# A rebuilt first stage, and weight loads moved behind a barrier, in a two-layer gated attention kernel

**Profiler page.** One profiled execution on the slowest core, in us unless ns is written; L12 is line 12 of the kernel. 1 busy time (PEld: TensorE's weight loads), 2 busy tenths in 40 slices (PEclk: granted clock), 3 DMA queues, 4 the chain that ended last, 5 costly groups with the idle time before them and its releaser, 6 DMA issues. The chain is left out here.

```text
span 563.7 us, 9519 instructions
## 1 busy us (share of the span) xinstructions
PE 488.6 (87%) x2970; PEld 432.4 (77%) x2970; DVE 405.4 (72%) x799; ACT 322.2 (57%) x690; POOL 252.2 (45%) x218
## 2 busy tenths in 40 slices
PE   3989999999999879679997954888567999999996
PEld 3968999999999769568885623777545888888885
DVE  3687878778888587648894353899649778787776
ACT  2466666666666434557762643667436656566652
POOL 2005555555555324635552740887422253355410
PEclk9998999999999965969997986899869999999999
DMA  8003000000000040125522784333000433322101
GB/s 258 29 1 95 2 1 3 1 0 0 0 0 0 5 146 28 49 78 166 172 73 65 222 236 148 91 91 90 1 1 1 134 93 95 93 93 75 50 8 37
DMA packets 48774, 38.45 MB, mean 68 GB/s; under 512 B 4069, under 2 KB 41509, under 8 KB 48741
## 3 DMA queue, kind: packets, MB, share of 16 engines
q1 hardware_dynamic: 42157, 33.06, 19.4%
q10 hardware_dynamic: 5560, 2.89, 2.0%
q0 software_dynamic: 1024, 2.10, 1.2%
HBM read 28.76 MB, written 9.27 MB: 67 GB/s over the span
## 5 line engine op out<-in xcount | busy, mean ns | idle before, releaser
L406 POOL TENSOR_TENSOR sb_weights<-sb_weights,sb_rden 128x616 f32<-128x616 f32 x64 | 77.7, 1214 | 67.1 <-DVE sb_rden L507 67.1
L1719 DVE TENSOR_TENSOR sb_fhidden<-sb_fsilu,ps_all 128x512 f32<-128x512 f32 x64 | 43.8, 685 | 31.4 <-ACT sb_fsilu L1649 28.6
L1527 POOL TENSOR_TENSOR sb_fws_lo<-sb_expert_w,sb_fws_hi 128x512 fp32r<-128x512 f32 x22 | 33.8, 1538 | 65.9 <-ACT sb_fws_hi L1524 65.1
L494 DVE TENSOR_REDUCE sb_neg_max<-ps_all 128x1 f32<-128x616 f32 x64 | 51.1, 799 | 12.2 <-PE ps_all L80 11.6
L1649 ACT ACTIVATE sb_fsilu<-ps_all 128x512 f32<-128x512 f32 x64 | 38.1, 597 | 34.1 <-PE ps_all L80 33.2
L482 ACT ACTIVATE sb_weights<-ps_all,sb_neg_max 128x616 f32<-128x616 f32 x64 | 50.5, 788 | 6.0 <-DVE sb_neg_max L494 5.9
L78 PE MATMUL ps_all<-sb_xn2T_hi,sb_fws_hi 128*128 128x512 f32 x128 | 51.1, 399 | 2.6 <-DVE sb_fhidden L1719 2.6
L1706 DVE TENSOR_TENSOR sb_fhid_lo<-sb_fhidden,sb_fhid_hi 128x512 fp32r<-128x512 f32 x64 | 52.7, 824 | 0.8 <-ACT sb_fhid_hi L1637 0.7
L79 PE MATMUL ps_all<-sb_xn2T_lo,sb_fws_hi 128*128 128x512 f32 x128 | 50.2, 392 | 0.0
L80 PE MATMUL ps_all<-sb_xn2T_hi,sb_fws_lo 128*128 128x512 f32 x128 | 50.1, 392 | 0.0
L1637 ACT CAST sb_fhid_hi<-sb_fhidden 128x512 fp32r<-128x512 f32 x64 | 39.5, 617 | 14.4 <-DVE sb_fhidden L1719 14.3
(11 more groups left out here) (294 smaller groups left out, 1588.4 us busy)
## 6 DMA issues: line engine op xcount, KB each, us to landing
sb_expert_w<-in_L_ffn_W_dram SPq DMA_DIRECT2D x24, 256.0 KB, 3.4
values<-sb_vstage SPq DMA_DIRECT2D x16, 308.0 KB
sb_vraw<-values SPq DMA_DIRECT2D x8, 576.0 KB, 4.2
sb_spread<-mix SPq DMA_DIRECT2D x8, 512.0 KB, 4.2
sb_expert_w<-in_L_ffn_w_gate_dram SPq DMA_DIRECT2D x8, 256.0 KB, 4.3
sb_expert_w<-in_L_ffn_w_up_dram SPq DMA_DIRECT2D x8, 256.0 KB, 4.5
sb_expert_w<-in_L_ffn_w_down_dram SPq DMA_DIRECT2D x8, 256.0 KB, 5.1
expert_in<-sb_zeros SPq DMA_DIRECT2D x8, 160.0 KB, 8.8
```

The lines of the kernel that those rows point to most:

```text
L406: pool.tensor_tensor(w, w, rden[:, u % 4:u % 4 + 1].to_broadcast([P, KEYS]), ALU.mult).then_inc(norm_done, 1)
L494: dve.tensor_reduce(neg_max[:, s % 2:s % 2 + 1], scores(s), AX.XY, ALU.max, negate=True).then_inc(max_done, 1)
L1719: dve.tensor_tensor(hidden[u % 2][:], silu[u % 2][:], up_bank(u, 1), ALU.mult).then_inc(mult_done, 1)
```

**Timings so far.**

| what | value |
|---|---|
| median of three runs (lowest, highest) | 565.59 us (562.44, 567.62) |
| profiled execution: its own time, its span | 565.44 us, 563.7 us |
| granted TensorE clock, mean | 0.929 |
| TensorE, VectorE, ScalarE, GpSimd busy | 87%, 72%, 57%, 45% |
| `prepare0`: last low part written | 41.7 us |
| first scores of `attention0` | 42.05 us |
| first scores of `attention1` | 343.15 us |

**Task.**

```python
x = x + tanh(g_xattn[0]) * L0_xattn(layernorm(x), ctx_768, Wq, Wk, Wv, Wout, bout)   # 8 heads of 128, keys of all batches
x = x + tanh(g_ffn[0])   * L0_ffn(layernorm(x), Wr, W1, W3, W2)                      # top-2 of 8 experts, capacity
x = x + tanh(g_xattn[1]) * L1_xattn(layernorm(x), ctx_768, Wq, Wk, Wv, Wo, bo)       # 16 heads of 64, 77 keys each
x = x + tanh(g_ffn[1])   * L1_ffn(layernorm(x), ...)                                 # 8 experts, all of them
```

**Patch.** In `prepare0` the jobs are put in another order: Wq, Wk, context, qk, Wv, four keys, vo, rows, four keys, values. Wq and Wk are now the first loads of their queues, Wv and the small loads go to SyncE's queue. TensorE does 14, 8 and 4 matmuls on a tile of zeros, into the slot of the job that follows, ahead of the jobs Wq, qk and the first key. The rows are scaled by GpSimd instead of VectorE, the row statistics come after Wk's low part, and ScalarE does one Tanh on constants at the start. `attention0` clears the first stage's semaphores on GpSimd. In `combine` SyncE no longer loads six weights of the last stage, nor waits for its stores; `attention1` does both on SyncE, the store waits ahead of the loads that need them.

```diff
-        CTX, WQ, WK, WV, QK, VO, XN = range(7)
-        K0 = 7
-        V0 = K0 + H0
+        WQ, WK, CTX, QK, WV = range(5)
+        KEY = [5, 6, 7, 8, 11, 12, 13, 14]
+        VO, XN = 9, 10
+        V0 = 15
         JOBS = V0 + KT
+        WARM = {WQ: 14, QK: 8, KEY[0]: 4}
...
         def _(sp):
+            sp.dma_start(wq[:], io["L0_xattn_Wq"]).then_inc(loaded["wq"], 16)
             sp.dma_start(ctx_rows[:, 0:KT - 1, :],
                          io["ctx"][0:(KT - 1) * P, :].rearrange("(t p) c -> p t c", p=P)).then_inc(loaded["ctx"], 16)
             sp.dma_start(ctx_rows[0:KLAST, KT - 1, :], io["ctx"][(KT - 1) * P:KEYS, :]).then_inc(loaded["ctx"], 16)
-            sp.dma_start(wq[:], io["L0_xattn_Wq"]).then_inc(loaded["wq"], 16)
-            sp.dma_start(wk[:], io["L0_xattn_Wk"]).then_inc(loaded["wk"], 16)
-
-            sp.wait_ge(zero_done, 1)
+            sp.dma_start(wv[:], io["L0_xattn_Wv"]).then_inc(loaded["wv"], 16)
+            sp.dma_start(g.bias0[:], io["L0_xattn_bout"].partition_broadcast(P)).then_inc(loaded["small"], 16)
...
         def _(act):
+            act.dma_start(wk[:], io["L0_xattn_Wk"]).then_inc(loaded["wk"], 16)
             act.dma_start(g.x[:], io["x"].rearrange("(t p) d -> p t d", p=P)).then_inc(loaded["x"], 16)
-            act.dma_start(wv[:], io["L0_xattn_Wv"]).then_inc(loaded["wv"], 16)
             act.dma_start(wout[:], io["L0_xattn_Wout"].rearrange("(h p) d -> p h d", p=P)).then_inc(loaded["wout"], 16)
...
+            act.wait_ge(zero_done, 2)
+            act.activation(table[:], g.minus_half[:], ACT.Tanh)
...
+            pool.wait_ge(rstd_done, 1)
+            for t in range(TT):
+                pool.tensor_scalar(xn[:, t, :], g.x[:, t, :], moments[:, t, 0:1], rstd[:, t:t + 1],
+                                   ALU.subtract, ALU.mult).then_inc(xn_done, 1)
...
+            dve.memset(warm[:], 0.0).then_inc(warm_done, 1)
             for j in range(JOBS):
-                if j == WV:
-                    dve.wait_ge(rstd_done, 1)
-                    layernorm_apply(dve, g.x, moments, rstd, xn, xn_done)
-                if j == QK:
+                if j == CTX:
+                    dve.wait_ge(loaded["x"], 16)
+                    layernorm_stats(dve, step, g.x, stats, moments)
+                    layernorm_variance(dve, moments, var_eps).then_inc(var_done, 1)
+                if j == KEY[0]:
                     dve.wait_ge(wout_hi, 1)
                     dve.tensor_tensor(wout_s.lo, wout[:], f32(wout_s.hi), ALU.subtract).then_inc(wout_lo, 1)
...
-            pe.wait_ge(ident_done, 2)
+            pe.wait_ge(warm_done, 1)
             for j in range(JOBS):
                 ps = slot(j)
                 wait(pe, lo_done, j - 3)
+                for _ in range(WARM.get(j, 0)):
+                    pe.matmul(ps[:, 0:BANK], warm[:, 0:P], warm[:], start=True, stop=True)
+                if j == 0:
+                    pe.wait_ge(ident_done, 2)
...
 def attention0(core, g, io):
...
         def _(pool):
+            for spent in g.spent:
+                pool.sem_clear(spent)
...
 def combine(core, g, io):
...
-            for i in range(2):
-                load_expert(sp, io, LAYER1_EXPERTS, i, g.expert_w[i], g.expert1_w_loaded[i])
-            for i in range(4):
-                sp.wait_ge(stored[i], 16 * JOBS // 4)
...
 def attention1(core, g, io):
...
                     b = turn * 2 + i
+                    for odd in range(2):
+                        sp.wait_ge(g.values_stored[2 * i + odd], (turn + 1) * 16)
                     sp.wait_ge(v_lo, b - 1)
                     load_values(sp, g, b, i)
 
+            for i in range(2):
+                load_expert(sp, io, LAYER1_EXPERTS, i, g.expert_w[i], g.expert1_w_loaded[i])
             turns(step, sp)
```

More of the change, by code:

```diff
@@ L86, in __init__ @@
     def __init__(self, nc, stack):
-        self.nc, self.stack = nc, stack
+        self.nc, self.stack, self.sems = nc, stack, []
     def scope(self, stack):
@@ L98, in sem @@
     def sem(self, name):
-        return self.stack.enter_context(self.nc.semaphore(name))
+        self.sems.append(self.stack.enter_context(self.nc.semaphore(name)))
+        return self.sems[-1]
 def wait(eng, sem, value):
@@ L170, in prepare0 @@
         gates_raw = c.sb("gates_raw", [P, 4])
+        warm = c.sb("warm", [P, F], BF16)
+        table = c.sb("table", [P, TT])
         loaded = {n: c.sem("a_ld_" + n) for n in ("x", "ctx", "wq", "wk", "wv", "wout", "small")}
-        ident_done, zero_done = c.sem("a_ident"), c.sem("a_zero")
+        ident_done, zero_done, warm_done = c.sem("a_ident"), c.sem("a_zero"), c.sem("a_warm")
         var_done, rstd_done, xn_done = c.sem("a_var"), c.sem("a_rstd"), c.sem("a_xn")
@@ L193, in evacuation @@
             if j in (WK, WV):
-                return ps.rearrange("p (h n) -> p h n", n=P)[:, :, 0:C], (wkT, wvT)[j - WK], 1.0
+                return ps.rearrange("p (h n) -> p h n", n=P)[:, :, 0:C], wkT if j == WK else wvT, 1.0
             if j == QK:
@@ L202, in evacuation @@
                 half = ps.rearrange("p (b n) -> p b n", b=2)[:, :, 0:KEYS // 2]
-                return half, g.keys0[:, j - K0, :].view("p (b n) -> p b n", b=2), 1.0
+                return half, g.keys0[:, KEY.index(j), :].view("p (b n) -> p b n", b=2), 1.0
             kt = j - V0
@@ L214, in _ @@
             sp.dma_start(ctx_rows[0:KLAST, KT - 1, :], io["ctx"][(KT - 1) * P:KEYS, :]).then_inc(loaded["ctx"], 16)
-            sp.dma_start(wq[:], io["L0_xattn_Wq"]).then_inc(loaded["wq"], 16)
-            sp.dma_start(wk[:], io["L0_xattn_Wk"]).then_inc(loaded["wk"], 16)
-            sp.wait_ge(zero_done, 1)
+            sp.dma_start(wv[:], io["L0_xattn_Wv"]).then_inc(loaded["wv"], 16)
+            sp.dma_start(g.bias0[:], io["L0_xattn_bout"].partition_broadcast(P)).then_inc(loaded["small"], 16)
+            sp.dma_start(g.bias1[:], io["L1_xattn_bo"].partition_broadcast(P)).then_inc(loaded["small"], 16)
+            sp.dma_start(gates_raw[:, 0:2], io["g_xattn"].partition_broadcast(P)).then_inc(loaded["small"], 16)
+            sp.dma_start(gates_raw[:, 2:4], io["g_ffn"].partition_broadcast(P)).then_inc(loaded["small"], 16)
+            sp.wait_ge(zero_done, 2)
             for e in range(E):
@@ L247, in _ @@
                                     base=0, pattern=[[-1, P]], channel_multiplier=1))
+            pool.memset(g.minus_half[:], -0.5).then_inc(zero_done, 1)
             pool.memset(g.zeros[:], 0.0).then_inc(zero_done, 1)
-            pool.memset(g.minus_half[:], -0.5).then_inc(zero_done, 1)
             pool.wait_ge(zero_done, 2)
@@ L256, in _ @@
             step = Chain(dve, g.dve_steps)
-            dve.wait_ge(loaded["x"], 16)
-            layernorm_stats(dve, step, g.x, stats, moments)
-            layernorm_variance(dve, moments, var_eps).then_inc(var_done, 1)
+            dve.memset(warm[:], 0.0).then_inc(warm_done, 1)
             for j in range(JOBS):
-                if j == WV:
-                    dve.wait_ge(rstd_done, 1)
-                    layernorm_apply(dve, g.x, moments, rstd, xn, xn_done)
-                if j == QK:
+                if j == CTX:
+                    dve.wait_ge(loaded["x"], 16)
+                    layernorm_stats(dve, step, g.x, stats, moments)
+                    layernorm_variance(dve, moments, var_eps).then_inc(var_done, 1)
+                if j == KEY[0]:
                     dve.wait_ge(wout_hi, 1)
@@ L287, in _ @@
                 elif j in (WQ, WK, WV):
-                    pe.wait_ge(loaded[("wq", "wk", "wv")[j - WQ]], 16)
-                    w, rows = ((wq, D), (wk, C), (wv, C))[j - WQ]
+                    name, w, rows = {WQ: ("wq", wq, D), WK: ("wk", wk, C), WV: ("wv", wv, C)}[j]
+                    pe.wait_ge(loaded[name], 16)
                     for h in range(H0):
@@ L307, in _ @@
                     pe.wait_ge(lo_done, QK + 1)
+                    h = KEY.index(j)
                     for b in range(2):
                         n = KEYS // 2
-                        last = matmul3(pe, ps[:, b * BANK:b * BANK + n], qk[:, j - K0, :],
+                        last = matmul3(pe, ps[:, b * BANK:b * BANK + n], qk[:, h, :],
                                        g.ctxT[:, b * n:(b + 1) * n])
@@ L319, in _ @@
                 last.then_inc(pe_done, 1)
+    g.spent = c.sems
 def attention0(core, g, io):
@@ L1123, in combine @@
         gathered = c.sb("gathered", [P, TT, TOPK, D])
-        staged = [c.sb(f"vstage{i}", [M, H1 // 2, D]) for i in range(4)]
+        staged = g.staged_values
         xn = c.sb("xn1", [P, TT, D])
@@ L1131, in combine @@
         pe_done, copied = c.sem("v_pe"), c.sem("v_copied")
-        stored = [c.sem(f"v_stored{i}") for i in range(4)]
+        stored = g.values_stored
         var_done, rstd_done, bias_done, pad_done = (c.sem("v_" + n) for n in ("var", "rstd", "bias", "pad"))
@@ L1863, in alloc @@
     g.values_loaded = [core.sem(f"values_loaded{i}") for i in range(2)]
```

(2 more changed lines are left out.)

**After the run.** Faster: a run takes 1.4% less time than it did.

The changed kernel takes 557.85 us (median; 557.31 to 558.42), the kernel before 565.64 us on the same chip: ratio 0.9861, 95% interval 0.9824 to 0.9898. That is 7.8 us, or 1.4%, and lies on the predicted 558 us. The profiled execution took 557.31 us, its span is 555.6 us, its mean granted clock 0.931 (0.929 before).

The account below looks back on a forecast made before the run. The prediction saw two limits: the first stage, which all engines leave together (4.8 us), and the barrier before the second attention (3.3 us). Together about 8 us of 565.6 us gave 557.6 us, predicted as 558 us, range 554 to 563 us.

Parts of the forecast that it names:

- 4.8 us for the first stage: First stage, which every engine must leave together: VectorE ends near 37 us instead of 41.73 us, gain about 4.8 us.
- 3.3 us for the barrier: Barrier between combine and second attention: TensorE starts near 339.8 us instead of 343.15 us, 3.3 us less.
- Wq lands at 6.5 to 7 us because it leads its queue: First stage loads: Wq and Wk lead both queues, so Wq lands at 6.5 to 7 us; before, turned only at 9.98 us.
- The 11.7 us from Wq to qk stay or lose 1 us by a higher clock: First stage, Wq's landing to qk: 11.7 us stay about the same or lose 1 us; qk ready at about 17.5 us.
- The prediction's fear that the zero matmuls overrun the load: First stage, TensorE: zero matmuls fill waits, but if they overrun a load they give up to 1 us back.
- VectorE then needs 19.5 us, of which some 2 us are waits: First stage after qk: VectorE has 15.2 us, 2.2 us for two subtractions and some 2 us of waits, ending near 37 us.
- GpSimd idles and can scale the rows for free: First stage: the 2.13 us of row scaling go from VectorE to GpSimd, which idles.
- Loads that SyncE issues until 341.77 us hold the barrier: End of combine: SyncE's weight loads hold TensorE until 343.15 us; without loads and store waits it starts 3.3 us earlier.
- The step that VectorE leaves last once the loads are gone: End of combine: without the loads and store waits VectorE ends last, so TensorE starts near 339.8 us.
- The zero matmuls disturb the first attention and the loads come late, 567 us: First attention: shifted clock gives low-clock stretches, first loads come late, both gains eaten, about 567 us; slower overall had 0.03.

**Why the prediction was right.**

**Main cause.** Two barriers are left earlier. The first is left earlier because the longest chain of the first stage, from Wq to the folded product qk and on to the keys, starts 3.8 us earlier and takes 9.6 instead of 11.7 us to qk; the second because SyncE, with weight loads and store waits that the second attention did not need yet, no longer holds it. (1) The first stage ended 4.8 us earlier in the profiles (first attention at 37.27 instead of 42.05 us). The new first stage alone gave a ratio of 0.9927 (0.9892 to 0.9961) and started the first attention at 35.88 us. (2) The barrier before the second attention now falls 0.74 us after VectorE's last work instead of 4.73 us. The moved loads and waits alone gave 0.9912 (0.9885 to 0.9938). Both together gave 0.9861 (0.9824 to 0.9898), 7.8 us.

**The terms of the sum.** The prediction was 4.8 us for the first stage and 3.3 us for the barrier. Measured in the profiles: 4.78 and 3.99 us.

- *Wq lands at 6.5 to 7 us because it leads its queue.* It was turned at 6.21 us. With the big loads alone put back in the old order, Wq was turned at 10.24 us and the first attention started at 41.18 us: only 0.9 us of the first stage's gain was left. That is not the load alone: TensorE stood 3.69 us for Wq there, and the clock fell to half for the transposes. The early Wq had a price that was not in the sum: x, behind Wk, arrived at 11.4 us instead of 6.4 us, and VectorE, which had to take the row statistics first, began qk's low part 0.74 us after its high part was written. The Trainium skill, "DMA: Bandwidth & Descriptors", section "Issuing engines are not separate DMA queues", says that transfers issued by different engines share the same 16 DMA engines and interleave, so that spreading them saves only issue time. The trace agrees in so far as x was issued only 0.47 us later than before, on the same queue, and landed 5 us later, behind Wk and beside Wq.
- *ScalarE has no term in the sum.* It needed one. In the kernel before, ScalarE issued loads until 8.41 us, loaded its function table until 9.72 us and began its first job at 9.73 us. In the changed kernel it began Wq's high part at 7.31 us, because four small loads had gone to SyncE's queue and the table was loaded from 2.46 us. Left as it was, ScalarE could have begun Wq's high part 2.4 us later at the earliest (an estimate from these rows), so the early Wq would have lost about half of its lead. All kernels with the new first stage kept both moves, and none shows them apart.
- *The 11.7 us from Wq to qk stay or lose 1 us by a higher clock.* Mis-sized: they became 9.6 us (6.21 to 15.78 us). The zero matmuls have TensorE at its upper level (2.4 GHz) before the real work: qk's 24 matmuls took 2.1 instead of 3.9 us, and Wq's transposes 1.06 instead of 1.94 us. With the zero matmuls alone taken out, both times came back and the first attention started at 39.95 us. The prediction's fear that the zero matmuls overrun the load was right in part: in two further profiles of the same first stage the 14 of them took 5.86 and 6.00 us instead of 4.48 us, and Wq was turned at 6.96 and 7.11 us. At qk that is not seen (15.80 and 15.95 us against 15.78 us): there VectorE began qk's low part as soon as the high part was written, while in the changed kernel's profile it was 0.74 us late for want of x. The Trainium skill, "TensorE: Matmul & The Clock Gate", section "Part 1: The HAM clock gate (the "warmup" mystery)", says that the low clock is the default state and that activity releases it. The trace of the kernel before agrees with the first half: the low level from the first matmul at 6.25 us. Activity alone was slow to release it: it rose only at about 26.2 us, where the distance between matmuls of 308 columns went from 0.26 to 0.14 us, although TensorE had been busy without a gap since 15.28 us.
- *VectorE then needs 19.5 us, of which some 2 us are waits.* Mis-sized the other way: 21.2 us (15.78 to 36.96 us), of which VectorE stood 4.7 us. The largest wait is for vo, which TensorE now makes between the keys:

```profile
24.13 1.22 DVE L281 TENSOR_TENSOR sb_vo_lo<-ps_all,sb_vo_hi 96x1024 fp32r<-96x1024 f32 x1 [1.62 <-ACT sb_vo_hi L246]
```

Another 1.3 us are waits for keys. TensorE had stood 1.51 us waiting for qk's low part, and the clock fell to 0.50 for 18 to 20 us. In the profile of the kernel with the new first stage alone TensorE stood 0.82 us, the clock did not fall, VectorE did not wait for these keys, and the stage ended 1.4 us earlier; the wait for vo was 1.56 us there too. qk came 1.7 us earlier than forecast (15.78 instead of 17.5 us) and VectorE took 1.7 us longer, so the forecast end of 37 us was met by 36.96 us. That is luck in this execution: the two further profiles of the same stage ended 0.8 and 1.4 us earlier.
- *GpSimd idles and can scale the rows for free.* GpSimd was indeed busy for only 2.9 of the first 42 us in the kernel before. Right for this order of jobs, but narrowly: they cost 6.87 us there instead of 2.13 us on VectorE, the last row came at 22.74 us, and TensorE turned the rows from 22.88 us. In the profile of the kernel with the store waits kept TensorE stood 0.45 us for the last of them. The move of the rows was not in the sum: VectorE scaled them before qk in the kernel before, and stood 1.26 us before qk's low part all the same. With vo and the rows put ahead of all keys TensorE waited for Wout and for the rows, the first key started at 22.33 us though qk had been complete at 15.53 us, and the first attention started at 40.88 us. So without the four keys in front 3.6 of the 4.8 us are lost.
- *Loads that SyncE issues until 341.77 us hold the barrier.* The start was right, the reading half right. With the loads moved and only the store waits kept, TensorE started 3.27 us after VectorE's end: the waits alone are worth 2.5 of the 4.0 us. The 1.4 us between SyncE's last issue and TensorE's start, which the prediction took for the barrier itself, held 0.6 us of store wait; the barrier without it is 0.74 us in the changed kernel. That is the better part of the 0.7 us by which the term was too small. Had only the loads been moved, that reasoning, with the 0.6 us of waiting in the trace as the whole price of the waits, would have promised about 3.3 us; 1.5 us came (4.73 to 3.27 us). The step that VectorE leaves last once the loads are gone was met only just: SyncE ended its last store at 333.50 us, VectorE at 333.52 us, and with the moved loads and waits alone SyncE left last, at 336.89 us against 336.58 us.
- *The zero matmuls disturb the first attention and the loads come late, 567 us.* Did not happen. The first 8 us of the first attention read a clock of 0.79 in both profiles, and the first attention and all up to combine's end took as long as before (4.78 us ahead at its start, 4.90 us ahead at the end). That also covers the clearing of the semaphores on GpSimd.

**What is not the change.** From the start of the second attention to the issue of the output store the changed kernel took 217.7 us, the kernel before 216.9 us. Over all eight profiles this stretch took 215.2 to 219.4 us: 215.2 us with the loads and waits alone moved, 219.4 us with the new first stage alone. One part is the second attention up to the load of the routers, 62.9 to 65.4 us, with the granted clock between 0.93 and 0.88. Another is the wait for the first weights of the last stage that are loaded after the mixing weights, 1.9 to 3.9 us. So the 0.8 us that the ledger seems to give back are within what one execution differs from another. What sets that difference was not isolated.

**Open.** Three ingredients of the first stage (loads, zero matmuls, order of the jobs) cost 3.9, 2.7 and 3.6 us when taken out one at a time, together more than the 4.8 us of the whole: each needs the others. The fourth, ScalarE's small loads and its table, was never taken out. What each brings alone in the old stage was not measured, nor what the rows would cost if VectorE still scaled them, nor a load order with x ahead of Wk. Why the clock fell in one of three profiles of the same stage is told only by what stood before it (TensorE idle for 1.51 us instead of 0.82 us); no run changed that alone.

**To carry to other kernels.**

At a barrier, list for every engine what it does last, and ask who needs it: prefetches and waits for stores can move behind the barrier together (the stores' source tiles must then live on behind it, as they do in the changed kernel), but remove both, since a wait that seems short in a trace may only be hidden by the issues in front of it. In a start-up stage, load first what heads the longest chain, see that every engine on the chain is free by then, and order the jobs so that the ones that need the late operands come later; an early result gains nothing if the next job in the in-order queue still waits. Matmuls on zeros before the first operand lands cost little here (they overran the load by up to 0.9 us in two of three profiles, and qk was not later), but the clock can still fall during a wait in the middle of the stage, as it did in the changed kernel's profile.

**What the runs showed of the hardware.**

- The granted clock in the rows reads 1.00 from the start of the span until its first fall, although the matmuls run at the low rate: without the zero matmuls qk's 24 matmuls took 3.9 us in a stretch that reads 1.00, with them 2.1 us. In these profiles the distance between matmuls told the level at the start of the kernel, and the clock column did not.
- The same first stage in three profiles started the first attention at 35.88, 36.45 and 37.27 us; the last one is the one with a fallen clock in the keys.
- The same 14 matmuls on zeros, from 1.27 us on, took 4.48, 5.86 and 6.00 us in these three profiles: the level rose at a different moment each time.
- Scaling eight 128 x 128 tiles by two values a row took 6.87 us on GpSimd and 2.13 us on VectorE.
- With the waits for the stores (308 KB each) kept at the end of combine and the loads moved, SyncE waited 3.6 us after it had issued the last store.
